# The landmark stage of a fused window attention, Nystrom attention and mixture-of-experts kernel: landmarks from averaged rows, four row tiles of 32, more work on POOL

### Which function is being tuned?

```python
h = (x - mu) * jax.lax.rsqrt(var + 1e-05) * ln_w + ln_b
qkv = h @ w_qkv
q, k, v = jnp.split(qkv, 3, axis=-1)
...
q = to_heads(q) * SCALE
...
l = n // M
q_l = q.reshape(b, HEADS, M, l, DIM_HEAD).mean(3)
k_l = k.reshape(b, HEADS, M, l, DIM_HEAD).mean(3)
sim1 = jnp.einsum('bhid,bhjd->bhij', q, k_l)
sim2 = jnp.einsum('bhid,bhjd->bhij', q_l, k_l)
sim3 = jnp.einsum('bhid,bhjd->bhij', q_l, k)
attn1 = jax.nn.softmax(sim1, -1)
attn2 = jax.nn.softmax(sim2, -1)
attn3 = jax.nn.softmax(sim3, -1)
attn2_inv = moore_penrose_iter_pinv(attn2)
out = attn1 @ attn2_inv @ (attn3 @ v)
```

### What was edited?

The stage is written anew, with the same pipeline of ticks and no hardware loop.

- The means over four tokens are taken of the transposed normalised rows (`mean_h`); k, its landmarks and the landmarks of q come from projections of the rows and of these means (`project_k`, two matmuls), q from a third (`project_q`) into another bank.
- A pair of heads is scored by a matmul on the 32 rows that hold the pair (`sims`, row tile j of 32 for pair j). The masking is of two heads in place of eight, is done by VectorE out of PSUM (`spread_ql`), and holds the scale of q.
- The values, attention 2 and the landmark keys are written where they are kept, without a copy in between.
- GpSimd divides attention 2 by its sums (`normalise`), computes the base of the residual sum (`residual_base`, two operations) and keeps the landmark keys (`keep_kl`). Row sums come from the sums of the exponentials and their reciprocals. Column sums are four matmuls with two columns each (`column_sums`), in place of one with 256.
- SyncE starts the stores of q, in place of ScalarE.
- The order of the work within a tick changes on every engine, as the loops over `TICKS` in the diff show. The next score matmuls wait for all exponentials of the image before, in place of pair by pair.

Functions whose operations are as before (`norm`, `transpose_p3`, `values`, `project_v`, `copy_p3`, `exp`, `copy_y`, `copy_v`) and most removed lines are left out of the diff. The base of the residual sum is no longer part of `norm`.

```diff
--- before.py
+++ after.py
@@ -625,23 +625,20 @@
         v_all, a_all, y_all, kl_all, q_dram = (keep[k] for k in ("v", "attn2", "y", "kl", "q_dram"))
         w = sb("w", [P, 3 * P])
         ln_w, ln_b, b_out = sb("ln_w", [P, 1]), sb("ln_b", [P, 1]), sb("b_out", [P, P])
-        hmask, halfones = keep["hmask"], sb("halfones", [P, P])
+        hmask, halves = keep["hmask"], sb("halves", [P, 2])
         hn = [sb(f"hn{i}", [P, 2, P]) for i in range(2)]
-        hT = [sb(f"hT{i}", [P, TOK]) for i in range(2)]
+        hT = [sb(f"hT{i}", [P, LKEYS]) for i in range(2)]
+        hsum = sb("hsum", [P, LM])
         qs = [sb(f"qs{i}", [P, TOK]) for i in range(2)]
         kc = [sb(f"kc{i}", [P, LKEYS]) for i in range(2)]
-        vs = [sb(f"vs{i}", [P, 2, P]) for i in range(2)]
-        ql = [sb(f"ql{i}", [P, LM]) for i in range(2)]
-        kl = [sb(f"kl{i}", [P, LM]) for i in range(2)]
-        qlx = [sb(f"qlx{i}", [P, LH, LM]) for i in range(2)]
-        nm = sb("nm", [P, 2, LP])
+        qlx = [sb(f"qlx{i}", [P, 2, LM]) for i in range(2)]
+        nm = [sb(f"nm{i}", [P, 2, LP]) for i in range(2)]
...
-        at = [sb(f"at{i}", [P, LP, LM]) for i in range(2)]
-        rsum, rmax, cmax = sb("rsum", [P, LP]), sb("rmax", [P, LP]), sb("cmax", [P, LP * LM])
+        rsum, rmax, cmax = sb("rsum", [P, LP]), sb("rmax", [P, LP]), sb("cmax", [P, LP])
...
@@ -652,24 +649,19 @@
         sim_ps = ps("sim", [P, LP, 512])
         block = ctx.enter_context(nc.Block())
...
+        TICKS = range(IMGS + 3)
+        def live(n):
+            return 0 <= n < IMGS
+        def rows(n, c):
+            return t[:, (2 * n + c) * P:(2 * n + c + 1) * P]
+        def attn2(n):
+            return a_all[:, n * LP * LM:(n + 1) * LP * LM].rearrange("p (j m) -> p j m", j=LP)
+        def vals(n):
+            return v_all[:, n * TOK:(n + 1) * TOK].rearrange("p (c d) -> p c d", c=2)
         @block.sync
         def _(sp):
@@ -678,163 +670,205 @@
...
+            sp.dma_start(halves[:, :], a["halves"]).then_inc(s["c_loaded"], 16)
...
+            for n in range(IMGS):
+                sp.wait_ge(s["q_done"], n + 1)
+                sp.dma_start(q_dram[:, n * TOK:(n + 1) * TOK], qs[n % 2][:, :]).then_inc(s[f"q_stored{n % 2}"], 16)
+            for par in range(2):
+                sp.wait_ge(s[f"q_stored{par}"], 16 * (IMGS // 2))
             sp.wait_ge(s["t_loaded"], 16 * (1 + LH))
         CONSTS = 16 * 6
         @block.tensor
         def _(pe):
+            def sims(n):
+                pe.wait_ge(s["qlx_done"], n + 1)
+                pe.wait_ge(s["k_done"], n + 1)
+                at_least(pe, s["pair_done"], LP * n)
+                for j in range(LP):
+                    r = slice(32 * j, 32 * j + 32)
+                    m = pe.matmul(sim_ps[:, j, 0:LKEYS], qlx[n % 2][r, :, :].rearrange("p h m -> p (h m)"), kc[n % 2][r, :],
+                                  start=True, stop=True)
+                m.then_inc(s["sim_ready"], 1)
+            def transpose_h(n):
+                pe.wait_ge(s["hn_ready"], n + 1)
+                at_least(pe, s["q_done"], n)
+                for c in range(2):
+                    m = pe.transpose(ht_ps[:, P * c:P * c + P], hn[n % 2][:, c, :], ident[:, :])
+                m.then_inc(s["hT_ready"], 1)
...
+            def column_sums(n):
+                pe.wait_ge(s["at_done"], n + 1)
+                pe.wait_ge(s["qlx_done"], min(n + 2, IMGS))
+                at_least(pe, s["col_done"], n)
+                for jj in range(2):
+                    for q in range(2):
+                        m = pe.matmul(qk_ps[64 * q:64 * q + 64, 384 + 2 * jj:386 + 2 * jj], attn2(n)[:, 2 * jj + q, :], halves[:, :], start=True, stop=True)
+                m.then_inc(s["col_ready"], 1)
+            def project_k(n):
+                pe.wait_ge(s["hmean_done"], n + 1)
+                at_least(pe, s["qlx_done"], n)
+                at_least(pe, s["col_done"], n - 2)
+                pe.matmul(qk_ps[:, 0:LKEYS], w[:, P:2 * P], hT[n % 2][:, :], start=True, stop=True)
+                pe.matmul(qk_ps[:, LKEYS:LKEYS + LM], w[:, 0:P], hT[n % 2][:, TOK:LKEYS], start=True, stop=True).then_inc(s["k_ready"], 1)
+            def project_q(n):
+                pe.matmul(ht_ps[:, TOK:2 * TOK], w[:, 0:P], hT[n % 2][:, 0:TOK], start=True, stop=True).then_inc(s["q_ready"], 1)
...
+            def transpose_y(n):
+                pe.wait_ge(s["yT_done"], n + 1)
+                at_least(pe, s["v_done"], min(n + 3, IMGS))
+                pe.transpose(v_ps[:, 384:512], yT[:, :], ident[:, :]).then_inc(s["y_ready"], 1)
             pe.wait_ge(s["c_loaded"], CONSTS)
...
+            for n in TICKS:
+                if live(n - 1):
+                    sims(n - 1)
                 if live(n):
...
+                    transpose_h(n)
+                if live(n - 2):
+                    transpose_p3(n - 2, 0)
+                if live(n - 3):
+                    transpose_y(n - 3)
+                if live(n - 2):
+                    transpose_p3(n - 2, 1)
+                if live(n - 2):
+                    column_sums(n - 2)
                 if live(n):
...
+                    project_k(n)
+                    project_q(n)
+                if live(n - 2):
+                    values(n - 2)
                 if live(n):
...
+                    project_v(n)
         @block.vector
         def _(dve):
...
+            def reciprocals(n):
+                dve.wait_ge(s["pair_done"], LP * n + LP)
+                at_least(dve, s["y_done"], n - 1)
+                at_least(dve, s["at_done"], n - 1)
+                dve.reciprocal(rs[n % 2][:, :], sums[n % 2][:, :]).then_inc(s["rs_ready"], 1)
+            def row_sums(n):
+                dve.wait_ge(s["rs_ready"], n + 1)
+                at_least(dve, s["rmax_done"], n)
+                dve.tensor_tensor(rsum[:, :], sums[n % 2][:, LP:], rs[n % 2][:, LP:], ALU.mult).then_inc(s["rsum_ready"], 1)
+                dve.wait_ge(s["rsum_ready"], n + 1)
+                dve.tensor_tensor(rmax[:, :], rmax[:, :], rsum[:, :], ALU.max).then_inc(s["rmax_done"], 1)
+            def maxima(n):
+                dve.wait_ge(s["sim_ready"], n + 1)
+                at_least(dve, s["pair_done"], LP * (n - 1))
+                dve.tensor_reduce(nm[n % 2][:, 0, :], sim_ps[:, :, 0:TOK], X, ALU.max, negate=True).then_inc(s["nm_ready"], 1)
+                dve.tensor_reduce(nm[n % 2][:, 1, :], sim_ps[:, :, TOK:LKEYS], X, ALU.max, negate=True).then_inc(s["nm_ready"], 1)
+            def scale_y(n):
+                dve.wait_ge(s["y_ready"], n + 1)
+                for hh in range(2):
+                    r = slice(64 * hh, 64 * hh + 64)
+                    m = dve.tensor_tensor(y_all[r, n * LP * LD:(n + 1) * LP * LD].rearrange("p (j d) -> p j d", j=LP),
+                                          v_ps[r, 384:512].rearrange("p (j e d) -> p j e d", j=LP, e=2)[:, :, hh, :],
+                                          rs[n % 2][r, 0:LP].unsqueeze(2).to_broadcast([64, LP, LD]), ALU.mult)
+                m.then_inc(s["y_done"], 1)
+            def mean_h(n):
+                dve.wait_ge(s["hT_done"], n + 1)
+                at_least(dve, s["hmean_done"], n)
+                dve.tensor_reduce(hsum[:, :], hT[n % 2][:, 0:TOK].rearrange("p (m l) -> p m l", l=4), X, ALU.add).then_inc(s["hsum_ready"], 1)
+                dve.wait_ge(s["hsum_ready"], n + 1)
+                dve.tensor_scalar(hT[n % 2][:, TOK:LKEYS], hsum[:, :], 0.25, None, ALU.mult).then_inc(s["hmean_done"], 1)
+            def spread_ql(n):
+                dve.wait_ge(s["k_done"], n + 1)
+                at_least(dve, s["sim_ready"], n - 1)
+                dve.tensor_tensor(qlx[n % 2][:, :, :], qk_ps[:, LKEYS:LKEYS + LM].unsqueeze(1).to_broadcast([P, 2, LM]),
+                                  hmask[:, LH:LH + 2].unsqueeze(2).to_broadcast([P, 2, LM]), ALU.mult).then_inc(s["qlx_done"], 1)
+            def column_max(n):
+                dve.wait_ge(s["col_ready"], n + 1)
+                at_least(dve, s["col_done"], n)
+                dve.tensor_tensor(cmax[:, :], cmax[:, :], qk_ps[:, 384:388], ALU.max).then_inc(s["col_done"], 1)
...
             dve.memset(rmax[:, :], 0.0).then_inc(s["max_init"], 1)
             dve.memset(cmax[:, :], 0.0).then_inc(s["max_init"], 1)
             dve.wait_ge(s["c_loaded"], CONSTS)
             dve.wait_ge(s["max_init"], 2)
...
+            norm(0)
+            for n in TICKS:
+                if live(n - 2):
+                    reciprocals(n - 2)
+                if live(n - 3):
+                    scale_y(n - 3)
+                if live(n - 1):
+                    maxima(n - 1)
                 if live(n):
...
+                    mean_h(n)
+                if live(n - 2):
+                    row_sums(n - 2)
+                if live(n) and live(n + 1):
+                    norm(n + 1)
                 if live(n):
...
+                    spread_ql(n)
+                if live(n - 2):
+                    column_max(n - 2)
```

(192 more changed lines are left out.)

61 lines of the change are left out of this document (removed).

### What does the profiler show before the change?

How to read it: one execution, slowest core, us unless ns; L and a number is a source line. 1 busy time by engine, 2 the same in 40 slices (tenths; PEclk the granted TensorE clock), 3 DMA queues, 4 the chain that set the end, 5 groups by cost and what they waited for, 6 DMA issues and landing times. The chain is left out here.

```text
span 1672.1 us, 43121 instructions
## 1 busy us (share of the span) xinstructions
PE 1301.4 (78%) x15550; PEld 1024.8 (61%) x15550; DVE 1074.0 (64%) x2685; ACT 845.0 (51%) x2146; POOL 695.3 (42%) x663
## 2 busy tenths in 40 slices
PE   5988889895788888889999977777506984869970
PEld 2665656664556556479999964444406873859860
DVE  2566766675799999257778769999422553725542
ACT  1455655563566666244654624444405762636640
POOL 2344443442111111035656654444051576674535
PEclk9899998998899999999999989999657986979995
DMA  3000000001000000072000030000012332535532
GB/s 46 20 26 24 25 25 20 26 20 40 25 19 16 16 17 18 1 224 71 4 4 4 4 92 23 22 22 22 20 39 62 103 104 75 146 106 150 137 98 69
DMA packets 144407, 82.96 MB, mean 50 GB/s; under 512 B 38976, under 2 KB 139008, under 8 KB 144256
## 3 DMA queue, kind: packets, MB, share of 16 engines
q1 hardware_dynamic: 118400, 51.42, 11.2%
q0 software_dynamic: 8192, 16.79, 3.5%
q10 hardware_dynamic: 17664, 12.59, 2.4%
HBM read 35.67 MB, written 40.89 MB: 46 GB/s over the span
## 5 line engine op out<-in xcount | busy, mean ns | idle before, releaser
L1088 POOL TENSOR_TENSOR pi_base<-pi_wy,pi_lin 128x320 f32<-128x320 f32 x192 | 159.3, 868 | 139.8 <-ACT pi_lin L1056 139.8
L524 POOL TENSOR_TENSOR wa_sc<-wa_sc,wa_mx 128x1024 f32<-128x1024 f32 x64 | 121.7, 1901 | 203.9 <-DVE wa_mx L339 203.9
L1692 DVE SCALAR_TENSOR_TENSOR moe_act<-moe_g,moe_ws,moe_sil 128x256 f32<-128x256 f32 x184 | 80.5, 479 | 162.3 <-ACT moe_sil L1544 154.4
L1746 POOL DMA_INDIRECT x_sorted<-moe_vn,moe_idx x128 | 124.6, 974 | 130.5 <-DVE moe_idx L1669 92.3
L1754 POOL DMA_INDIRECT moe_gb<-y_sorted,moe_idx x128 | 122.5, 957 | 105.0 <-DMA y_sorted<-moe_yo 48.6
L1489 PE MATMUL moe_y<-moe_ws,moe_act 128*128 128x128 f32 x736 | 101.7, 283 | 50.5 <-DVE moe_yo L1699 50.4
L1489 PEld LDWEIGHTS moe_y<-moe_ws,moe_act 128*128 128x128 f32 x736 | 99.1, 198 | 58.8 <-DVE moe_act L1692 54.1
L1070 DVE SCALAR_TENSOR_TENSOR pi_cub<-pi_ps,pi_wy 128x320 f32<-128x320 f32 x192 | 94.3, 491 | 63.0 <-ACT pi_lin L1056 44.2
L897 POOL TENSOR_TENSOR lm_qlx<-lm_ql,keep_hmask 128x512 f32<-128x512 f32 x32 | 33.3, 1042 | 236.5 <-DVE lm_ql L813 236.5
L1055 ACT ACTIVATE pi_w<-pi_ps 128x256 f32<-128x256 f32 x192 | 88.4, 460 | 82.9 <-PE pi_ps L996 82.9
L333 DVE TENSOR_TENSOR wa_sc<-wa_s,wa_bm 128x512 f32<-128x512 f32 x128 | 82.2, 684 | 53.8 <-PE wa_s L216 53.8
(11 more groups left out here) (221 smaller groups left out, 3297.9 us busy)
## 6 DMA issues: line engine op xcount, KB each, us to landing
x_sorted<-pi_zeros SPq DMA_DIRECT2D x8, 1472.0 KB
moe_xr<-x_sorted SPq DMA_DIRECT2D x92, 128.0 KB
y_sorted<-moe_yo SPq DMA_DIRECT2D x92, 128.0 KB, 1.8
wa_x_in<-in_x ACTq DMA_DIRECT2D x16, 256.0 KB, 2.8
wa_kx<-wa_kT SPq DMA_DIRECT2D x256, 16.0 KB
q_scratch<-lm_qs ACTq DMA_DIRECT2D x32, 128.0 KB, 1.7
at_qT<-q_scratch ACTq DMA_DIRECT2D x32, 128.0 KB
out<-keep_t SPq DMA_DIRECT2D x32, 128.0 KB
```

What stands on the lines that cost most here:

```text
L524: pool.tensor_tensor(sc[u][:, :, :], sc[u][:, :, :], mx[u][:, :].unsqueeze(2).to_broadcast([P, HEADS, E]), ALU.subtract).then_inc(s["sub_d ...
L1088: pool.tensor_tensor(base[i][:, :, :], wy[i][:, :, :], lin[i][:, :, :], ALU.subtract).then_inc(s[f"base_done{i}"], 1)
L1746: pool.indirect_dma_start(out=x_sorted[c][:, :], out_offset=bass.IndirectOffsetOnAxis(ap=idx[:, k, CT * c + T:CT * c + T + 1], axis=0), in ...
```

### How long did it take before?

| | |
|---|---|
| median of 3 executions | 1675.52 us (1673.1 to 1676.16) |
| the profiled execution | 1673.86 us, span 1672.1 us |
| first and last score matmul of the stage | 420.1 and 667.2 us |
| first and last exponential over 256 keys (L879) | 428.0 and 672.3 us, the last being the fourth of its image, about 2.2 us behind its first; so (672.3 - 2.2 - 428.0) / 31 = 7.8 us a tick |
| engines' busy time in 580 to 620 us | PE 33.38, PEld 23.90, DVE 36.93, ACT 27.09, POOL 5.21 of 40 us |
| granted TensorE clock there | 1.00 |

### Did it help?

| | before | after |
|---|---|---|
| median | 1674.31 us (1671.17 to 1676.16, 4 runs) | 1774.99 us (1768.08 to 1781.59, 4 runs) |
| span of the profiled execution | 1672.1 us | 1772.2 us |
| first to last exponential over 256 keys | 244.3 us | 422.5 to 773.3: 350.8 us |
| a tick (that time less 2.2, by 31) | 7.8 us | 11.2 us |

The account below looks back on a forecast made before the run. The ring of waits between exponentials bounds the landmark stage: 6.3 us plus 3.12 us of exponentials makes 9.4 us a tick against 7.8, about 50 us in 31 ticks, taken as 44. Forecast 1719 us, range 1692 to 1740.

Parts of the forecast that it names:

- the exponentials ring with the copies of k and q: Landmark stage: exponentials free the score banks, scores and maxima follow, ScalarE copies k and q first; 3.12 us plus 4.86 us between.
- relief of VectorE buys nothing: Landmark stage: some 2.5 us of work leave VectorE, the fullest engine, but ScalarE's own ring is as long.
- The sum of 6.3 us between the exponentials of two images: Landmark stage, per tick: 0.8 + 1.0 + 2.0 + 0.7 + 1.5 + 0.3 us in place of 4.86.
- Some taken off, 44 in place of 50 us, for overlap: Landmark stage total: about 50 us over 31 ticks, cut to 44 for overlapping small operations and perhaps quicker row tiles.
- TensorE's durations taken from rows at full clock: TensorE in the landmark stage: for example projections at 0.30 us for 320 columns, from the profile's 2.42 us over 8.
- The three terms of the sum that are TensorE's: Landmark stage, per tick: 0.8 us wait and scores, about 1.0 us transposes, about 1.5 us to project k and q.
- VectorE's terms: Landmark stage, per tick: scaling of y 0.5 us and maxima 1.5 us, then mean_h with scaling 0.7 us with waits.
- the strongest way to the other side: Landmark stage: closely following scores, sums and projections plus lighter VectorE give 7.3 us a tick, about 1660 us; faster 0.12.

### Why the forecast had the direction and missed the size

The main cause of the measured 100 us is a longer chain of waits in each of the 32 images, made by the new order of the work, and a TensorE clock that was at half for much of the stage, because the engine idled in those waits: with its idle time filled, the clock was full. A tick below is the time from one image's exponentials to the next one's. Worked out from the runs:

- 43 us are the clock: with matmuls that compute nothing in TensorE's idle time, and nothing else changed, the granted clock was 1.00 and the kernel took 1731.7 us in place of 1775.0 (49 us, if the stage alone is compared in the two profiled executions).
- About 42 us are the order at full clock: a tick took 9.58 us with the new order and 8.27 us with the new arithmetic in the old order, 1.31 us in 32 images. The kernel in the old order took 1699.6 us, 32 us less than the filled one and not 42, as its own clock was still low in the first ticks and in each fourth one.
- The rest, 11 to 15 us, stays with the new arithmetic: 8.27 against 7.8 us a tick, and 1696.8 us for the old order with matmuls that compute nothing, less the 10 us by which those held up the scores.

The steps of the forecast:

- *That the exponentials ring with the copies of k and q, and that relief of VectorE buys nothing.* Right. VectorE's busy time from the first to the last exponential fell from 220.8 to 138.2 us while that stretch grew from 244.3 to 350.8 us.
- *The sum of 6.3 us between the exponentials of two images.* Right, for a full clock: with the clock held up it was 6.47 us, and term by term 0.9 us to the first transpose (0.8 in the sum), 1.0 for the transposes (1.0), 2.1 for scaling y and the maxima (2.0), 0.7 for the means (0.7), 1.5 for the projections (1.5), 0.3 for the copy of q (0.3).
- *Some taken off, 44 in place of 50 us, for overlap.* Wrong, slightly: at full clock the kernel was 56 us slower than before. The steps of the chain added up to 6.47 us with no overlap to take off.
- *TensorE's durations taken from rows at full clock.* This is the step that failed. The forecast made the time between exponentials 1.4 us longer, in which TensorE mostly waits, and took most of the score matmuls off it, and never asked what the clock would do: a fall of the clock was put at nothing, without a reason. Measured, the granted clock was 0.65 over the stretch against 0.99 before. The three terms of the sum that are TensorE's grew from 0.9, 1.0 and 1.5 us to 1.5, 1.8 and 2.75 us in a tick at 1.2 GHz, together 2.7 us; VectorE's terms stayed as they were (2.1 and 0.7 us). The chain then was 9.13 us in place of 6.47, so the low clock lengthened just the part that the new order had put on the critical path. The Trainium skill, in "TensorE: Matmul & The Clock Gate", section "HAM oscillation — how this bites in real kernels", describes a kernel in which the waits for transfers between short bursts of matmuls throttle the clock again each time. By that the stage would swing between the two levels, and the trace agrees in part: windows of one tick read 0.50, 0.65 and 0.85 in the same stage, but in those at 0.50 the clock did not come up between the waits at all.
- *That the strongest way to the other side was a faster stage.* The range was open on the wrong side. The slower way, TensorE at half clock in every tick, could be estimated from the same sum: with TensorE's 0.8, 1.0 and 1.5 us taken twice, 6.3 us become 9.6, and with 3.1 us of exponentials a tick is 12.7 us. The trace has 12.2 us where the clock reads 0.50.

One swap on VectorE, the maxima ahead of the scaling of y, gave 29 us back (1745.9 us), though the clock stayed near 0.70; at full clock it shortens a tick from 9.58 to 8.56 us, most of what the whole old order gives. The whole old order gave 75 us back (1699.6 us). The sparse matmuls alone do not hold the clock down: in the old order, with the same row tiles and column sums, it stood at 0.96 for most of the stage. Filling took the long ticks out of that kernel too, but ended too late for the next scores, and the stage was no shorter for it.

What stays open is how the last 11 to 15 us divide between the means, which now stand in the chain, the third projection and the missing hardware loop; none was tried alone. The 43 and 42 us are not independent either, since a shorter chain also brings the clock back. And no run tells which side of the idling sets the clock, the length of the single pauses or the amount of work between them.

### What carries over to other kernels?

In a software pipeline with one set of score banks, draw the chain from the end of one image's exponentials to the start of the next before moving work between engines; work taken from a fuller engine is worth nothing if the chain through the others gets longer, and an operation that waits for something late must not stand, on an in-order engine, ahead of one that the chain needs. Where a change takes matmuls away or adds waits around them, sum the chain twice, with TensorE's steps at full and at half clock, and let the range hold both. Whether the clock is at fault is told by one run that fills TensorE's idle time, as long as the filling ends before the next useful matmul may start.

### What did the runs show of the hardware?

- More matmuls made the kernel faster. Twenty-four records of 124 columns a tick (twelve matmuls, two records each), none of them needed, raised the granted clock from 0.65 to 1.00 in the running stage and took 43 us off. Without them the clock read 0.56 from 580 to 620 us, although TensorE was busy in 31.2 of these 40 us (busy time that the low clock itself had stretched) and its idle time ahead of the scores was only 1.4 to 1.9 us.
- Four row tiles of 32 together take as long as one. All eight score records took 0.82 us at full clock, against 2.42 us for the same columns over 128 rows. Started pair by pair, the last pair alone was done 0.85 us behind the end of the exponentials (565.29 to 566.14, with the maxima starting at 566.18). Started together, all four were done 0.96 us behind it (561.60 to 562.56), so starting early what could start early gained 0.1 us. The Trainium skill, in "TensorEngine Tiling (Array Packing)", section "Key Properties", has it that tiles load weights and multiply in parallel; the 0.82 us agrees.
- The same kernel can begin slowly and recover: in the old order the clock was 0.60 from 420 to 460 us and 0.96 from there to 660. The tick that starts with the scores at 443 us has all the work of the later ones and was the last of the slow start: TensorE was busy in 9.9 of 10.2 us at 0.54, and the clock read 1.00 in the 6.8 us behind it.
